# A new order of work in a small-head attention: copies behind maxima, values products spread over steps, turned outputs in the bank rotation

**Trace summary.** How to read it: one execution, slowest core, us unless ns; L and a number is a source line. 1 busy time by engine, 2 the same in 40 slices (tenths; PEclk the granted TensorE clock), 3 DMA queues, 4 the chain that set the end, 5 groups by cost and what they waited for, 6 DMA issues and landing times.

```text
span 1563.0 us, 21384 instructions
## 1 busy us (share of the span) xinstructions
PE 1285.6 (82%) x6356; PEld 769.4 (49%) x6360; DVE 865.3 (55%) x1853; ACT 761.8 (49%) x1546; POOL 329.0 (21%) x332
## 2 busy tenths in 40 slices
PE   5188868897887888889999799989999799616996
PEld 3054545453554544435565454644565354405785
DVE  4086348626741864567737676476647676384430
ACT  2086438436842862357625675356635566102231
POOL 2142224123311420131103211141103211001322
PEclk9599989998998998899999999999999899857999
DMA  6800350071008002070002700072001800401643
GB/s 213 95 1 1 70 52 1 1 105 18 1 25 97 1 5 105 1 146 17 0 1 46 143 0 0 0 137 52 0 0 30 159 0 0 145 31 41 176 142 74
DMA packets 70384, 83.30 MB, mean 53 GB/s; under 512 B 4450, under 2 KB 65714, under 8 KB 69940
## 3 DMA queue, kind: packets, MB, share of 16 engines
q1 hardware_dynamic: 66804, 76.18, 24.0%
q0 software_dynamic: 3520, 6.37, 1.9%
HBM read 44.71 MB, written 12.65 MB: 37 GB/s over the span
## 4 chain that ended last, share of the span: by engine, by line
PE 67%; DVE 8%; issue 7%; ACT 7%; DMA 5%; SPq 4%; POOL 1%; ACTq 0%; DVEq 0%; POOLq 0%
PE PS L431 8%; PE PS L415 7%; PE PS L585 6%; PE PS L907 6%; PE PS L599 4%; PE PS L763 4%; PE PS L851 4%; PE PS L1255 4%; PE PS L857 4%; PE PS L1237 3%; PE PS L403 3%; SPq L1009 3%; PE PS L405 3%; DMA kl_stack<-ring 3%; ACT ring L665 3%
## 5 line engine op out<-in xcount | busy, mean ns | idle before, releaser
L665 ACT ACTIVATE ring<-ring,negmax 128x512 f32<-128x512 f32 x256 | 176.1, 715 | 129.6 <-DVE negmax L713 127.5
L713 DVE CUSTOM_DVE_ANT_0 ring<-PS,kl_stack 128x512 f32<-128x512 f32 x256 | 165.0, 684 | 77.0 <-PE PS L574 77.0
L484 ACT ACTIVATE ring<-PS,negmax 128x512 f32<-128x512 f32 x256 | 174.2, 685 | 67.2 <-DVE negmax L511 56.4
L511 DVE TENSOR_REDUCE negmax<-PS 128x1 f32<-128x512 f32 x256 | 164.7, 682 | 40.1 <-PE PS L405 39.8
L753 POOL TENSOR_SCALAR kl_stack<-vals,tscale 128x2048 f32<-128x2048 f32 x64 | 126.3, 1975 | 267.0 <-DVE negmax L713 267.0
L585 PE MATMUL PS<-ident,ring 128*128 128x128 f32 x1024 | 144.9, 293 | 19.2 <-ACT ring L665 17.8
L585 PEld LDWEIGHTS PS<-ident,ring 128*128 128x128 f32 x1024 | 122.9, 151 | 58.4 <-ACT ring L665 29.8
L415 PEld LDWEIGHTS PS<-ident,ring 128*128 128x128 f32 x1024 | 116.7, 143 | 64.9 <-issue 41.2
L574 PE MATMUL PS<-k_stack,q_stack 97*128 97x512 bf16 x256 | 79.9, 415 | 75.1 <-DMA k_stack<-pen_rows 36.9
L415 PE MATMUL PS<-ident,ring 128*128 128x128 f32 x1024 | 139.8, 280 | 0.5
L403 PE MATMUL PS<-k_stack,q_stack 128*128 (+1 forms) x256 | 104.0, 406 | 29.2 <-DMA kl_stack<-ring 17.9
(11 more groups left out here) (172 smaller groups left out, 2269.2 us busy)
## 6 DMA issues: line engine op xcount, KB each, us to landing
q_stack<-ring SPq DMA_DIRECT2D x16, 512.0 KB, 8.2
k_stack<-ring SPq DMA_DIRECT2D x32, 256.0 KB, 7.5
kl_stack<-ring SPq DMA_DIRECT2D x32, 256.0 KB, 8.2
qk_parts<-ring SPq DMA_DIRECT2D x12, 512.0 KB, 2.9
q_stack<-qk_parts SPq DMA_DIRECT2D x24, 256.0 KB, 14.1
k_stack<-qk_parts SPq DMA_DIRECT2D x24, 256.0 KB, 15.8
q_stack<-in_L_cond_fc1s SPq DMA_DIRECT2D x4, 1024.0 KB, 5.1
q_stack<-in_L_cond_fc2s SPq DMA_DIRECT2D x4, 1024.0 KB, 8.2
```

What stands on the lines that cost most here:

```text
L484: nc.scalar.activation(p, PS[:, q, :], ACT.Exp, bias=negmax[:, s.slot % 2, q:q + 1], scale=1.0, accum_out=rsum[:, s.slot, q:q + 1]).then_i ...
L511: nc.vector.tensor_reduce(negmax[:, par, q:q + 1], PS[:, q, :], AX.X, ALU.max, negate=True).then_inc(a.mx, 1)
L665: nc.scalar.activation(p, p, ACT.Exp, bias=negmax[:, n % 2, q:q + 1], scale=-1.0).then_inc(a.ex, 1)
L713: nc.vector.tensor_tensor_reduce(probs[par][:, q * L:(q + 1) * L], PS[:, q, :], bias_ring[:, par * RB + q * L:par * RB + (q + 1) * L], -1. ...
```

**Timings so far.**

| | before |
|---|---|
| time, median of 3 runs | 1563.08 us (1562.02 to 1564.61) |
| time of the profiled execution | 1565.01 us |
| its span | 1563.0 us |
| TensorE busy, matmul (PE) | 1285.6 us, 82% |
| TensorE weight load (PEld) | 769.4 us, 49% |
| VectorE busy (DVE) | 865.3 us, 55% |
| ScalarE busy (ACT) | 761.8 us, 49% |
| GpSimd busy (POOL) | 329.0 us, 21% |

**Reference program.**

```python
scores = jnp.einsum('bhqd,bhkd->bhqk', q, k) / np.sqrt(hd).astype(np.float32)
scores = scores - torus_dist[:, None, :, :] * torus_scale[None, :, None, None]
scores = jnp.where(pad, NEG_INF, scores)
attn = jax.nn.softmax(scores, axis=-1)
out = jnp.einsum('bhqk,bhkd->bhqd', attn, v)
out = jnp.transpose(out, (0, 2, 1, 3)).reshape(B, L, D)
x = x + out @ Wout
```

**Patch.** The names of the lines: scores L574, maxima L713, exponentials L665, turned probabilities L585, their copies L654 (ScalarE) and L656 (VectorE), values products L599, copy of their result L672, turned output L613, its division L722 and L724, second turn L619, its copy L676.

- VectorE takes all four maxima of a head first and copies kt 1 and 2 of the head before behind them; ScalarE copies kt 0 and 3 in every step. (Before, ScalarE had 0 and 2, and in one step of four 3 as well.)
- The values product of a group of four heads is spread: kt 0 and 1 two steps behind its last head, kt 2 three behind, kt 3 four behind, each with its own count on the semaphore. Before, kt 0 came in the step that turns that last head, one step behind it, and the others in the two steps after.
- The turned output and the second turn take their place in the rotation of banks 4, 5 and 7, five and six steps behind; bank 6 holds only values products.

The count of every kind of instruction on the data stays as it was.

```diff
         TURN0 = (4, 5, 7)
-        COPY0_ACT = [(0, 2), (0, 2), (0, 2, 3), (0, 2)]
+        STEPS0 = H + 7
...
+        def turning_order(t):
+
+            gr, c = group_of(t, 5), half_of(t, 6)
+            here = t >= 1 and t <= H
+            return ([("out", gr)] if gr is not None else []) + ([("probs", t - 1, 0)] if here else []) + \
+                ([("normed", c)] if c is not None else []) + ([("probs", t - 1, kt) for kt in (1, 2, 3)] if here else [])
+
+        turned0 = {what: i for i, what in enumerate(w for t in range(STEPS0) for w in turning_order(t))}
+
+        def turning_bank(b, *what):
+
+            use, r = divmod(b * len(turned0) + turned0[what], len(TURN0))
+            return use, r, PS[:, TURN0[r], :]
...
# attn0_pe
-            for t in range(H + 1):
-                gr, j = t // 4 - 1, t % 4
-                if t < H:
-                    scores(t)
-                if j == 3 and gr >= 0:
-                    turn_out(gr)
-                if j == 0 and gr == 2:
-                    turn_normed(0)
-                if t >= 1:
-                    turn_probs(t - 1, 0)
-                    turn_probs(t - 1, 1)
-                if gr >= 0 and j in (1, 2):
-                    weigh_values(gr, (1, 3)[j - 1])
-                if t >= 1:
-                    turn_probs(t - 1, 2)
-                    turn_probs(t - 1, 3)
-                if gr >= 0 and j in (0, 1):
-                    weigh_values(gr, (0, 2)[j])
-            for kt in range(1, QT):
-                weigh_values(GROUPS - 1, kt)
-            turn_out(GROUPS - 1)
-            turn_normed(1)
+            for t in range(STEPS0):
+                if t < H:
+                    score(t, 0)
+                if group_of(t, 5) is not None:
+                    turn_out(group_of(t, 5))
+                if t < H:
+                    score(t, 1)
+                if group_of(t, 2) is not None:
+                    weigh_values(group_of(t, 2), 0)
+                if t < H:
+                    score(t, 2)
+                    score(t, 3)
+                if 1 <= t <= H:
+                    turn_probs(t - 1, 0)
+                if half_of(t, 6) is not None:
+                    turn_normed(half_of(t, 6))
+                if 1 <= t <= H:
+                    turn_probs(t - 1, 1)
+                for kt, lag in ((1, 2), (2, 3), (3, 4)):
+                    if group_of(t, lag) is not None:
+                        weigh_values(group_of(t, lag), kt)
+                if 1 <= t <= H:
+                    turn_probs(t - 1, 2)
+                    turn_probs(t - 1, 3)
...
# attn0_act
+            for t in range(STEPS0):
                 if t < H:
-                    exponentials(t, 0)
-                if 0 in mine:
+                    exponential(t, 0)
+                if 1 <= t <= H:
                     evac0(nc.scalar, b, t - 1, 0)
+                if half_of(t, 6) is not None:
+                    copy_normed(half_of(t, 6))
                 if t < H:
-                    exponentials(t, 1)
-                if j == 0 and gr == 2:
-                    copy_normed(0)
-                if 2 in mine:
-                    evac0(nc.scalar, b, t - 1, 2)
+                    exponential(t, 1)
+                if group_of(t, 4) is not None:
+                    copy_raw(group_of(t, 4))
                 if t < H:
-                    exponentials(t, 2)
-                if 3 in mine:
+                    exponential(t, 2)
+                    exponential(t, 3)
+                if 1 <= t <= H:
                     evac0(nc.scalar, b, t - 1, 3)
-                if t < H:
-                    exponentials(t, 3)
-                if j == 2 and gr >= 0:
-                    copy_raw(gr)
-            copy_raw(GROUPS - 1)
-            copy_normed(1)
...
# attn0_dve
+            for t in range(STEPS0):
                 if t < H:
                     maximum(t, 0)
                     maximum(t, 1)
-                if 1 in mine:
-                    evac0(nc.vector, b, t - 1, 1)
+                if group_of(t, 5) is not None:
+                    normalise(group_of(t, 5))
                 if t < H:
                     maximum(t, 2)
-                if j == 3 and gr >= 0:
-                    normalise(gr)
-                if t < H:
                     maximum(t, 3)
-                if 3 in mine:
-                    evac0(nc.vector, b, t - 1, 3)
-            normalise(GROUPS - 1)
+                if 1 <= t <= H:
+                    evac0(nc.vector, b, t - 1, 1)
+                    evac0(nc.vector, b, t - 1, 2)
```

More of the change, by code:

```diff
@@ L279, in __init__ @@
                 self.rec = sem(name + "_rsum")
-                self.on = sem(name + "_normed")
                 self.ct = sem(name + "_normedT")
-                self.o = sem(name + "_out")
                 self.stack = sem(name + "_stack")
@@ L562, in cond_seq_kernel, with group_of, half_of @@
         TURN0 = (4, 5, 7)
-        COPY0_ACT = [(0, 2), (0, 2), (0, 2, 3), (0, 2)]
+        STEPS0 = H + 7
+        def group_of(t, lag):
+            head = t - lag
+            return head // 4 if 0 <= head < H and head % 4 == 3 else None
+        def half_of(t, lag):
+            head = t - lag
+            return head // 8 if 0 <= head < H and head % 8 == 7 else None
+        def turning_order(t):
[7 more added lines that the diff above has]
+            return use, r, PS[:, TURN0[r], :]
         def attn0_pe(b):
@@ L567, in attn0_pe, with score @@
             R = 6 * HD0 + 1
-            def scores(t):
+            def score(t, q):
                 n = b * H + t
[L571 to L575, removed]
+                if n > 0:
+                    nc.tensor.wait_ge(a.mx, (n - 1) * QT + q + 1)
+                nc.tensor.matmul(PS[:, q, :], q_stack[0:R, t, q * P:(q + 1) * P], k_stack[0:R, t, :],
+                                 start=True, stop=True).then_inc(a.s, 1)
             def turn_probs(t, kt):
@@ L580, in turn_probs @@
                     nc.tensor.wait_ge(a.ex, (n + 1) * QT)
-                use, r = divmod(n * QT + kt, 3)
+                use, r, to = turning_bank(b, "probs", t, kt)
                 if use > 0:
@@ L584, in turn_probs @@
                 for q in range(QT):
-                    mm = nc.tensor.transpose(PS[:, TURN0[r], q * P:(q + 1) * P],
+                    mm = nc.tensor.transpose(to[:, q * P:(q + 1) * P],
                                              probs[n % 2][:, q * L + kt * P:q * L + (kt + 1) * P], ident[:, :])
@@ L589, in weigh_values @@
             def weigh_values(gr, kt):
[L590 to L597, removed]
+                m, n = b * GROUPS + gr, b * H + 4 * gr
+                if kt == 0 and m > 0:
+                    nc.tensor.wait_ge(a.raw, m)
+                for h in range(4):
+                    use, r, _ = turning_bank(b, "probs", 4 * gr + h, kt)
+                    nc.tensor.wait_ge(a.free[r], use + 1)
                 for h in range(4):
@@ L601, in weigh_values @@
                                           start=(kt == 0), stop=(kt == QT - 1))
-                if kt == QT - 1:
-                    mm.then_inc(a.pv, 1)
+                mm.then_inc(a.pv, 1)
             def turn_out(gr):
[L606 to L611, removed]
+                use, r, to = turning_bank(b, "out", gr)
@@ L612, in turn_out @@
+                nc.tensor.wait_ge(a.raw, b * GROUPS + gr + 1)
+                if use > 0:
+                    nc.tensor.wait_ge(a.free[r], use)
                 for q in range(QT):
-                    mm = nc.tensor.transpose(PS[:, 6, q * P:(q + 1) * P], oraw[:, q * P:(q + 1) * P], ident[:, :])
+                    mm = nc.tensor.transpose(to[:, q * P:(q + 1) * P], oraw[:, q * P:(q + 1) * P], ident[:, :])
                 mm.then_inc(a.ot, 1)
             def turn_normed(c):
-                nc.tensor.wait_ge(a.on, b * GROUPS + 2 * c + 2)
+                use, r, to = turning_bank(b, "normed", c)
@@ L618, in turn_normed @@
+                for gr in (2 * c, 2 * c + 1):
+                    done, at_, _ = turning_bank(b, "out", gr)
+                    nc.tensor.wait_ge(a.free[at_], done + 1)
+                if use > 0:
+                    nc.tensor.wait_ge(a.free[r], use)
                 for q in range(QT):
-                    mm = nc.tensor.transpose(PS[:, 6, q * P:(q + 1) * P], onorm[:, q, c * P:(c + 1) * P], ident[:, :])
+                    mm = nc.tensor.transpose(to[:, q * P:(q + 1) * P], onorm[:, q, c * P:(c + 1) * P], ident[:, :])
@@ L648, in evac0 @@
             if n >= SLOTS0:
-                eng.wait_ge(a.pv, (n - SLOTS0) // 4 + 1)
+                eng.wait_ge(a.pv, (n - SLOTS0) // 4 * QT + kt + 1)
             eng.wait_ge(a.t, n * QT + kt + 1)
-            r = (n * QT + kt) % 3
-            dst, src = probsT0[n % SLOTS0][:, kt * L:(kt + 1) * L], PS[:, TURN0[r], :]
+            _, r, src = turning_bank(b, "probs", t, kt)
+            dst = probsT0[n % SLOTS0][:, kt * L:(kt + 1) * L]
             if eng is nc.scalar:
@@ L659, in attn0_act, with exponential @@
```

(48 more changed lines are left out.)

**Outcome.** The kernel now needs 2.8% less time.

The changed kernel takes 1520.75 us (median of 4 runs, 1517.26 to 1522.21) against 1563.66 us before in the same comparison (4 runs, 1562.02 to 1564.61): a ratio of 0.9723, with a 95% interval from 0.9705 to 0.9742. That is 42.9 us less. The profiled execution after is the quickest of its runs (1517.26 us, span 1515.3 us), so the two spans differ by a little more, 47.7 us.

A forecast was written before the change was run, and what follows sets the result against it. Waits between engines set the attention loop of layer 0, with TensorE the floor at 4.1 us a head against 4.72. Sixteen periods at 1.7 us gave 27 us, less 2 at the edges, 25 us: 1538 us, range 1527 to 1553.

The forecast's parts named there:

- second point: Layer 0 attention: maxima go ahead of the copies, so transposes find their exponentials ready; no size of its own.
- The wait that the forecast named: TensorE's wait for the copied values result, 4.1 us in four times, removed by a turned output one step later.
- the term for the period: Layer 0 attention: four heads fall from 18.89 to about 17.2 us; 16 periods times 1.7 us is 27 us.
- floor of 4.1 us: TensorE's own work for a head, summed from scores, turns, values product and a quarter turned output: estimated 4.1 us.
- allowance above it: Period put at 4.3 us a head, not 4.1, for uneven spread, VectorE's extra copy and banks held longer.
- The uneven spread: Values products: two of about 1 us in one step, none in another; a reason for 4.3 us a head.
- The edges: Where each attention sequence fills and drains, some gain is lost, taken as 2 us.
- The rival: Three banks held so long that turns wait about 0.5 us a head, ending at 1579 us; slower given 0.07.
- third point: Bank 6 freed, so the next group's products wait for neither division nor second turn; no size of its own.

**Why the forecast had the direction right and the size too small.**

The forecast was 1538 us with a range from 1527 to 1553; measured were 1520.75 us, 42.9 us less than before instead of 25.

**The main cause.** In the kernel before, copies of the turned probabilities stood in the queues of VectorE and ScalarE in front of maxima and exponentials, some of which had all they needed. Each copy waits for a turn on TensorE; the turns of the next head wait for the last exponential; so turn, copy, maximum, exponential and turn formed a ring that was longer than TensorE's work for a head. Put behind the maxima and exponentials in the kernel before, with nothing else changed, the copies brought 1532.61 against 1565.07 us (ratio 0.9796), 32 of the 43 us; with the new sharing of the copies between the engines as well it was 1533.97 against 1564.01 us (0.9803). With place and sharing of the copies alone put back into the changed kernel, it took 1577.24 us, 13 more than before the change. The forecast named this order too, as its second point, but gave it no size of its own.

In the kernel before, VectorE idled 1.64 us in front of such a copy until 124.90 us, while the scores of its third maximum, from a run of four that TensorE began at 121.08 us, lay ready. The Trainium skill says of this chip in "TensorE: Matmul & The Clock Gate", section "Architectural detail: the array is 16× 32×32, not 1× 128×128", that ScalarE and VectorE take their queues strictly in order; the trace agrees, with that 1.64 us.

**Two rings, not one.** In the kernel before, VectorE's order alone gave 1558.63 us against 1564.86 (6 us), ScalarE's alone 1563.17 (2 us), both together 1532.61 against 1565.07 (32 us), with the same engine making the same copies as before. These times fit two rings, one over each engine's copies and nearly as long as the other: opening one leaves the other. This is why no single wait in the trace before told the size: each of them looked like 9 to 18 us in all.

**The wait that the forecast named.** It saw that TensorE waited 4.1 us, in four times, for the copy of the values result in the first sequence, and counted on the later turned output to remove it. The wait went, but it was mostly a symptom. With the copies alone moved, and the turned output where it was, the same wait fell from 16.6 to 2.9 us in all four sequences, and 30 us or more were gained. With the turned output alone a step later, the kernel took 1561.11 against 1564.01 us: the wait fell to 2.8 us, and others took its place. Of these, 13.4 us came from the edit itself, which holds bank 6 longer, so that run does not show what the wait alone was worth. With the copies out of the way the early copy and late turn of the values result are worth 7 us (1526.88 us without them, ratio 0.9768 against 0.9723).

**The step that failed: the term for the period.** The forecast said "I therefore put the period at about 17.2 us, 4.3 a head, not 4.1", since the spread is uneven and the banks are held longer, so 16 periods at 1.7 us less. The period became 15.87 us, so the term was 3.0 us, and 16 times that is 48 us. Two things were mis-sized. The floor of 4.1 us was too high: it was added up from a step in which TensorE was held up (the weight loads of the turns at 113.28 waited 0.39 us for an exponential), and it took the turns twice at 1.02 us. After the change the same pieces read 3.87 us a head, with the turns at 0.97 and 0.93 us, and the period itself gives 3.97. The smaller sizes stood in the kernel before already, in the next step of the same period, where scores read 0.87 us and turns 0.97:

```profile
117.32 1.04 PE L574 MATMUL PS<-k_stack,q_stack 97*128 97x512 bf16 x4
...
118.19 1.04 PE L585 MATMUL PS<-ident,ring 128*128 128x128 f32 x8
...
119.16 0.62 PE L599 MATMUL PS<-wq1buf,vals 128*32 128x512 f32 x1
```

And the allowance above it was not needed: TensorE was busy 43.58 of 44 us in the middle of the first sequence, and the waits for banks that the forecast feared came to 1.7 us in front of turns behind the division and 1.9 us behind ScalarE's copies (1.1, 0.5 and 0.3), over all four sequences.

**The uneven spread** of the values products was counted against the change; the spread is part of the gain. With the values products back in their old steps, the changed kernel took 1531.91 us (ratio 0.9795), 11 us more. What it does for VectorE, scores that come before the second product instead of behind both, was read from one place in the timeline (an idle time of 1.13 us) and not measured by itself. The two smaller parts, 7 and 11 us, exceed the 13 us that the copies left over (1533.97 us with them alone, 1520.75 with all), so they do not simply add up; without the copies' new place the whole rest of the change costs 13 us.

**The edges** were taken as a loss of 2 us. From first score to output projection the four attention stages took 85.32, 85.92, 85.30 and 85.30 us before and 73.09, 73.08, 73.07 and 72.29 after (starts in the timelines): 50.3 us less, a little more than the 48 of the periods. So what lies outside the 16 periods gained some 2 us, where 2 us had been taken off. From the last of these projections to the end the profiled execution after took 2.8 us longer (977.8 against 975.0 us), where the work is the same; executions of one kernel differ by more (1517.26 to 1522.21 us), and no run looked into it.

**The rival**, banks held so long that turns wait, did not come about in the whole change. It shows where the copies went back: the changed kernel then waits 17.7 us in front of turns for the division to free a bank. The forecast's third point, bank 6 free for the next group's products, was small: their waits for that bank came to 2.6 us over all four sequences before, and are gone after.

**What to carry to other kernels.**

In an engine that takes its work in order, put what feeds the next step (maxima, exponentials) in front of what only clears the last one (copies out of PSUM), so long as the buffers allow it; a copy that waits for another engine holds back all behind it. Look for the ring, not for the longest wait: taking one wait away by a later step brought 3 us and new waits, one engine's order alone 6 or 2 us, both 32. When every engine's busy share says that one engine could be full, and the new order leaves it nothing to wait for, forecast its own work, read from start to start in a step without pauses, and add only a margin that rows support.
